# Output rows of the first expert stage: stored in slot order and gathered by token, in place of a scatter by token

**Profile.** The page is one execution under the profiler, slowest core; times in us unless marked ns, Lnnn a source line. Parts: engine busy times, 40 slices in busy tenths (PEclk is TensorE's granted clock), DMA queues, the critical chain, the costliest instruction groups (busy, mean ns, idle before and its releaser), DMA issues.

```text
span 337.0 us, 7582 instructions
## 1 busy us (share of the span) xinstructions
PE 263.9 (78%) x2414; PEld 195.1 (58%) x2415; DVE 215.0 (64%) x629; ACT 145.3 (43%) x347; POOL 180.8 (54%) x289
## 2 busy tenths in 40 slices
PE   2847699898806938995999999999976499998840
PEld 1837599787703514542555555554656389887740
DVE  3388366555449977763578787888488546655425
ACT  3590244333204940253467576677634034433310
POOL 2300777777714211274558777778621477777740
PEclk9999599999965975558589999999997589999995
DMA  7980111112140578763102211000201121112218
GB/s 232 411 309 2 39 55 54 54 54 47 49 140 1 149 217 258 227 206 130 43 9 92 86 46 66 7 3 3 64 3 53 25 54 52 56 47 50 54 45 244
DMA packets 32531, 31.45 MB, mean 93 GB/s; under 512 B 3121, under 2 KB 28082, under 8 KB 32498
## 3 DMA queue, kind: packets, MB, share of 16 engines
q1 hardware_dynamic: 29494, 24.96, 22.8%
q0 software_dynamic: 2944, 6.04, 7.0%
q10 hardware_dynamic: 60, 0.02, 0.0%
HBM read 18.36 MB, written 12.45 MB: 91 GB/s over the span
## 4 chain that ended last, share of the span: by engine, by line
PE 44%; DVE 17%; POOL 15%; DMA 11%; issue 9%; ACT 2%; SPq 2%; ACTq 0%; DVEq 0%; POOLq 0%
POOL y_d L432 8%; POOL arena L426 7%; PE bank L1117 6%; PE bank L1211 5%; DVE mh L938 5%; PE bank L1217 5%; PE bank L1275 5%; PE bank L1128 4%; DMA arena<-xn_d,tok_g 4%; PE bank L1090 3%; PE bank L1297 3%; PE bank L1233 3%; PE bank L1066 2%; DMA ks<-sp_d 2%; DVE x L874 2%
## 5 line engine op out<-in xcount | busy, mean ns | idle before, releaser
L636 ACT ACTIVATE arena<-bank 128x512 f32<-128x512 f32 x96 | 56.1, 599 | 39.1 <-PE bank L1233 38.9
L426 POOL DMA_INDIRECT arena<-xn_d,tok_g x46 | 45.7, 994 | 41.2 <-DVE tok_s L817 27.8
L1117 PE MATMUL bank<-xsT,arena 128*128 128x128 f32 x368 | 53.5, 291 | 1.7 <-ACT xsT L545 1.4
L432 POOL DMA_INDIRECT y_d<-ys_sb,tok_s x46 | 45.4, 987 | 16.2 <-issue 11.3
L1128 PE MATMUL bank<-experts,arena 128*128 x368 | 51.2, 282 | 0.1
L1117 PEld LDWEIGHTS bank<-xsT,arena 128*128 128x128 f32 x368 | 47.1, 200 | 5.7 <-ACT xsT L545 2.6
L938 DVE TENSOR_REDUCE mh<-bank 128x2 f32<-128x512 f32 x64 | 42.3, 686 | 11.6 <-PE bank L1217 11.3
L493 POOL TENSOR_SCALAR_AFFINE_SELECT arena<-arena 128x512 f32<-128x512 f32 x64 | 40.4, 636 | 13.4 <-ACT arena L636 12.5
L1128 PEld LDWEIGHTS bank<-experts,arena 128*128 128x128 f32 x368 | 44.6, 191 | 2.0 <-issue 0.9
L551 ACT ACTIVATE arena<-bank,arena 128x128 f32<-128x128 f32 x92 | 28.8, 364 | 39.2 <-PE bank L1117 39.2
L1211 PE MATMUL bank<-cb 64*128 64x128 bf16 (+1 forms) x192 | 34.9, 273 | 13.0 <-DMA ks<-sp_d 5.7
(11 more groups left out here) (117 smaller groups left out, 385.1 us busy)
## 6 DMA issues: line engine op xcount, KB each, us to landing
sp_d<-spl SPq DMA_DIRECT2D x32, 192.0 KB, 3.9
experts<-in_experts SPq DMA_DIRECT2D x8, 578.0 KB, 9.6
qz<-sp_d SPq DMA_DIRECT2D x16, 192.0 KB
ks<-sp_d SPq DMA_DIRECT2D x16, 192.0 KB
xn_d<-xn SPq DMA_DIRECT2D x8, 256.0 KB, 4.6
arena<-y_d SPq DMA_DIRECT2D x8, 256.0 KB, 3.4
x<-in_x SPq DMA_DIRECT2D x4, 256.0 KB, 4.7
out<-x SPq DMA_DIRECT2D x4, 256.0 KB, 2.4
```

Of the source, the lines that this page charges most:

```text
L426: pool.indirect_dma_start(xs_sb[:, t % RING, :], None, xn_d[:, :], bass.IndirectOffsetOnAxis(ap=tok_g[:, t:t + 1], axis=0)).then_inc(e_xs[ ...
L432: pool.indirect_dma_start(y_d[:, :], bass.IndirectOffsetOnAxis(ap=tok_s[:, t:t + 1], axis=0), ys_sb[:, t % OUT, :], None).then_inc(e_st[f] ...
L636: act.activation(pT[:, g % 2, u, :], bank[2 + u % 2][:, :], ACT.Exp, scale=SCALE).then_inc(a_e, 1)
L1117: mm = pe.matmul(bank[2 + 2 * (k % 2) + c // 2][:, (c % 2) * P:(c % 2 + 1) * P], ew[:, k % WRING, c * P:(c + 1) * P], xsT[:, k % 2, :], st ...
```

**Old kernel.**

| | before |
|---|---|
| time, median of 3 runs | 338.54 us (336.02 to 744.76) |
| profiled execution, its own time | 338.95 us |
| its span in the profile | 337.0 us |
| mean granted TensorE clock | 0.874 of full |
| busy PE / DVE / ACT / POOL | 263.9 / 215.0 / 145.3 / 180.8 us |
| gathers of both expert stages (L426, POOL) | 46, mean 994 ns, 45.7 us |
| scatters of both expert stages (L432, POOL) | 46, mean 987 ns, 45.4 us |
| share of the chain that ended last: scatters / gathers on POOL | 8% / 7% |
| combine of quad 0: four of L874; statistics: four of L701, four of L705 | 1.14; 0.87 and 0.38 us |

**Computes.**

```python
def experts(x):                                # x = layernorm(...), 2048 x 128
    probs = softmax(x @ w_gate + b_gate)       # 8 experts
    e, p = argmax(probs), max(probs)
    y = relu(x @ W1[e] + b1[e]) @ W2[e] + b2[e]    # 128 -> 512 -> 128
    return y * p
x = x + 0.5 * experts(layernorm(x))
x = x + attention(layernorm(x))                # RMS norm, 16 heads of 8, causal, residual on the normed x
x = x + 0.5 * experts(layernorm(x))
```

**Modification.** In the first expert stage each output tile is now stored as it stands, in slot order, by SyncE. GpSimd issues no scatters there. VectorE works out, in a new function `row_places`, the slot of each token as a row number, while the tiles run. After the last store has landed, GpSimd issues sixteen gathers, one for each tile of tokens, with the calculations of the normalisation's scale (`ln_scale`) between them, and VectorE's combine waits on them: by single tile in quad 0, by quad behind it. VectorE's order in the quads changes too: the last quad's combine and statistics come behind the first quad's v. The second expert stage keeps its scatters and its four loads. The new constant `C_J` holds 0, 128, 256, ...; declarations of tiles and semaphores are left out below.

```diff
@@ -102,7 +103,8 @@
     c[:, C_BEFORE:C_BEFORE + P] = np.where(e_ < i[:, None] // NT, NOTOK * e_ + P * j_, 1e9)
     c[:, C_TOK:C_TOK + NT] = P * np.arange(NT) - NOTOK + i[:, None]
     c[:, C_J0] = i % NT == 0
-    c[:, C_SELF:C_END] = P * np.arange(NS) + i[:, None]
+    c[:, C_SELF:C_J] = P * np.arange(NS) + i[:, None]
+    c[:, C_J:C_END] = P * np.arange(NT)
     return c
...
@@ -336,11 +351,17 @@
                         sp.wait_ge(ln_xa[2 * f], q + 1 if f == 0 else q - 1)
                     sp.dma_start(tok_view(xn_d, q), xn[:, 4 * q:4 * q + 4, :]).then_inc(xn_st[f], 16)
-            def y_loads(f):
+            def sorted_stores():
+
+                for t in range(NS):
+                    sp.wait_ge(e_yc[0], t + 1)
+                    sp.dma_start(ysort_d[t * P:(t + 1) * P, :], ys_sb[:, t % OUT, :]).then_inc(e_st[0][t % OUT], 16)
+
+            def y_loads():
                 for k in range(OUT):
-                    sp.wait_ge(e_st[f][k], 16 * ((NS - k + OUT - 1) // OUT))
+                    sp.wait_ge(e_st[1][k], 16 * ((NS - k + OUT - 1) // OUT))
                 for q in range(NQ):
-                    sp.dma_start(yg[:, 4 * q:4 * q + 4, :], tok_view(y_d, q)).then_inc(y_ld[f][q], 16)
+                    sp.dma_start(yg[:, 4 * q:4 * q + 4, :], tok_view(y_d, q)).then_inc(y_ld[q], 16)
             def split_stores(*seqs):
...
@@ -376,7 +397,7 @@
                         "s i n -> s (i n)"), mT[12 * j:12 * j + 12, half, :]).then_inc(a_m[half], 16)
             xn_stores(0)
-            y_loads(0)
+            sorted_stores()
             sp.wait_ge(static_s, STK + 2)
             split_stores(0, 1)
             stack_load(0)
...
@@ -428,9 +449,9 @@
                                             ).then_inc(e_xs[f][t % RING], 16)
                 def scatter(t):
-                    pool.wait_ge(e_yc[f], t + 1)
+                    pool.wait_ge(e_yc[1], t + 1)
                     pool.indirect_dma_start(y_d[:, :], bass.IndirectOffsetOnAxis(ap=tok_s[:, t:t + 1], axis=0),
-                                            ys_sb[:, t % OUT, :], None).then_inc(e_st[f][t % OUT], 16)
+                                            ys_sb[:, t % OUT, :], None).then_inc(e_st[1][t % OUT], 16)
                 pool.wait_ge(xn_st[f], 16 * NQ)
                 if f == 0:
...
@@ -442,15 +463,32 @@
                 for t in range(NS):
                     if t + AHEAD < NS:
                         gather(t + AHEAD)
-                    scatter(t)
+                    if f == 1:
+                        scatter(t)
             pool.wait_ge(cst_s, 16)
             for q in range(NQ):
                 ln_scale(0, q)
             expert_tiles(0)
-            for q in range(NQ):
-                ln_scale(1, q)
+            def y_gathers(q, first=0, last=4):
+
+                for t in range(4 * q + first, 4 * q + last):
+                    pool.indirect_dma_start(yg[:, t, :], None, ysort_d[:, :],
+                                            bass.IndirectOffsetOnAxis(ap=sloti[:, t:t + 1], axis=0)
+                                            ).then_inc(y_row[t] if q == 0 else y_quad[q - 1], 16)
+            pool.wait_ge(r_tok[0], 4)
+            for k in range(OUT):
+                pool.wait_ge(e_st[0][k], 16 * ((NS - k + OUT - 1) // OUT))
+            y_gathers(0)
+            y_gathers(1)
+            ln_scale(1, 0)
+            y_gathers(2)
+            ln_scale(1, 1)
+            y_gathers(3, 0, 2)
+            ln_scale(1, 2)
+            y_gathers(3, 2, 4)
+            ln_scale(1, 3)
             def residual(b, op):
...
@@ -805,6 +843,9 @@
                                   ).then_inc(r_sel[f], 1)
                 dve.tensor_scalar(sel[:, :], cst[:, C_TJ:C_TJ + NS], begp[:, :], None, ALU.is_equal
                                   ).then_inc(r_sel[f], 1)
+                if f == 0:
+                    dve.tensor_tensor(cnt[:, :], count, cst[:, C_E16:C_E16 + NE], ALU.subtract).then_inc(r_ch[0], 1)
+                    chained[0] += 1
                 dve.tensor_tensor(sh[:, :, :], lg[:, :, :], mx[:, :].unsqueeze(2).broadcast_to((P, NT, NE)),
                                   ALU.subtract).then_inc(r_sh[f], 1)
                 dve.wait_ge(r_tp[f], 1)
...
@@ -812,10 +853,29 @@
                 dve.wait_ge(r_tp[f], 2)
                 dve.tensor_scalar(tok_g[:, :], bank[6][:, 0:NS], float(NOTOK), None, ALU.add).then_inc(r_tok[f], 1)
-                chain(f, dve.scalar_tensor_tensor(pad[:, :], bank[6][:, 0:NS], 0.0, cst[:, C_SELF:C_END],
+                chain(f, dve.scalar_tensor_tensor(pad[:, :], bank[6][:, 0:NS], 0.0, cst[:, C_SELF:C_J],
                                                   ALU.is_equal, ALU.mult))
                 dve.scalar_tensor_tensor(tok_s[:, :], bank[6][:, 0:NS], float(NOTOK), pad[:, :], ALU.add, ALU.add
                                          ).then_inc(r_tok[f], 1)
+
+            def row_places():
+
+                j_row = cst[:, C_J:C_J + NT].unsqueeze(1).broadcast_to((P, NE, NT))
+                dve.wait_ge(r_ch[0], chained[0])
+                chain(0, dve.scalar_tensor_tensor(cnt[:, :], cst[:, C_E16:C_E16 + NE], 1.0 - P, cnt[:, :],
+                                                  ALU.mult, ALU.add))
+                chain(0, dve.tensor_tensor(gtj[:, :, :], cnt[:, :].unsqueeze(2).broadcast_to((P, NE, NT)), j_row,
+                                           ALU.is_gt))
+                chain(0, dve.tensor_reduce(ntl[:, :], gtj[:, :, :], AX.X, ALU.add))
+                dve.wait_ge(one_s, 1)
+                chain(0, dve.tensor_tensor_scan(endt[:, :], ones8[:, :], ntl[:, :], 0.0, ALU.mult, ALU.add))
+                chain(0, dve.tensor_tensor(endt[:, :], endt[:, :], ntl[:, :], ALU.subtract))
+                chain(0, dve.tensor_tensor(shift[:, :], endt[:, :], cst[:, C_E16:C_E16 + NE], ALU.subtract))
+                chain(0, dve.tensor_tensor(moved[:, :, :], shift[:, :].unsqueeze(1).broadcast_to((P, NT, NE)),
+                                           onehot[:, :, :], ALU.mult))
+                chain(0, dve.tensor_reduce(movedf[:, :], moved[:, :, :], AX.X, ALU.add))
+                dve.scalar_tensor_tensor(sloti[:, :], movedf[:, :], float(P), slotf[:, :], ALU.mult, ALU.add
+                                         ).then_inc(r_tok[0], 1)
             def probabilities(f):
                 dve.wait_ge(r_ex[f], 1)
...
@@ -859,6 +919,8 @@
                 dve.wait_ge(e_all, 16 * NE)
                 for t in range(WRING):
                     weights(t, t)
+                if f == 0:
+                    row_places()
                 relu(0, 0, 0)
                 for k in range(RING):
                     step(k, 0, k)
...
@@ -869,12 +931,18 @@
                     step(t, NS // RING, t % RING, do_w=t + WRING < NS, do_h=t + 1 < NS)
             def combine(f, q):
-                dve.wait_ge(y_ld[f][q], 16)
+                if f == 1:
+                    dve.wait_ge(y_ld[q], 16)
+                elif q > 0:
+                    dve.wait_ge(y_quad[q - 1], 64)
                 for t in range(4 * q, 4 * q + 4):
+                    if f == 0 and q == 0:
+                        dve.wait_ge(y_row[t], 16)
                     i1 = dve.scalar_tensor_tensor(x[:, t, :], yg[:, t, :], pr[:, t:t + 1], x[:, t, :],
                                                   ALU.mult, ALU.add)
                 i1.then_inc(comb[f], 1)
+            dve.memset(ones8[:, :], 1.0).then_inc(one_s, 1)
             ln_stats(0, 0)
             ln_stats(0, 1)
             dve.wait_ge(w_sum, 1)
...
@@ -943,16 +1011,22 @@
                                       bank[n % 2][:, :].rearrange("p (h n) -> p h n", h=4), AX.X, ALU.max
                                       ).then_inc(a_mx, 1)
-            for q in range(NQ):
+            for q in range(3):
                 combine(0, q)
                 ln_stats(1, q)
                 if q > 0:
                     ln_apply(1, q - 1)
             quad_rest(0)
+            quad_v(0)
+            combine(0, 3)
+            ln_stats(1, 3)
+            quad_split3(0)
+            ln_apply(1, 2)
+            quad_rest(1)
+            quad_v(1)
             ln_apply(1, 3)
-            quad_v(0)
-            quad_split3(0)
-            for q in range(1, NQ):
+            quad_split3(1)
+            for q in range(2, NQ):
                 quad_rest(q)
                 quad_v(q)
                 quad_split3(q)
...
```

More of the change, by code:

```diff
@@ L76 @@
 C_SELF = C_J0 + 1
-C_END = C_SELF + NS
+C_J = C_SELF + NS
+C_END = C_J + NT
 FLOOR = 1.5 * 2.0 ** 30
@@ L164, in build @@
         lane = sb("lane", [P, NT])
+        cnt = sb("cnt", [P, NE])
+        gtj = sb("gtj", [P, NE, NT])
+        ntl = sb("ntl", [P, NE])
+        endt = sb("endt", [P, NE])
+        shift = sb("shift", [P, NE])
+        ones8 = sb("ones8", [P, NE])
+        moved = sb("moved", [P, NT, NE])
+        movedf = sb("movedf", [P, NT])
+        sloti = sb("sloti", [P, NT], U32)
         full = sb("full", [P, P])
@@ L210, in build @@
```

(8 more changed lines are left out.)

**Estimate beforehand.** GpSimd's commands paced the old loop; freeing it gains about 7.4 us, but sixteen serial gathers delay quad 0's split and the scores, so 338.5 + 4.5 = 343 us, range 337 to 349.

**Outcome.** Change in run time: +1.2%.

| | before | after |
|---|---|---|
| time, median of 10 runs | 337.94 us | 341.24 us |
| ratio to before, 95% interval | | 1.0118 [1.0072, 1.0164] |
| profiled execution, its own time | 338.95 us | 340.32 us |
| its span | 337.0 us | 338.6 us |
| mean granted TensorE clock | 0.874 | 0.875 |

The ratio is over the fast executions alone, those within 1.5% of the fastest of the same kernel, so it is not the quotient of the two medians.

What follows compares the result with a forecast made beforehand.

Steps and rivals of the forecast that it cites:

- The tile loop: First expert stage without scatters: runs at TensorE's 1.90 us a tile, rows in memory near 87.3 us against 94.7.
- VectorE's new calculation of row numbers: First expert stage, row_places on VectorE: should hide in the first tile's slow weights phase.
- The queue of gathers: GpSimd behind the loop: 16 x 1.28 = 20.5 us plus about 3.4 us for four scale calculations; sixteenth starts near 111.
- The landing of a gather: Behind the loop: a gather lands up to 3.6 us after its start, the eighth near 99, the sixteenth near 114.
- VectorE's order: Last quad's combine (1.14) and statistics (0.87 + 0.38) precede quad 0's split, done near 118 us instead of 113.40.
- the load of the first stack: Before the attention: the scores start behind this load, at 126.40 us before, near 131 after the change.
- The way to the other side: About 334 us if gathers land without queueing, first stack's load shrinks from 13 us to about 5, and VectorE keeps up.
- everything behind shifts: All work behind the scores' start comes 4.5 us later: 338.5 + 4.5 = 343 us.

**Why the prediction was right.**

**Main cause.** The change is slower because SyncE can store the first quad's split only 3.95 us later (116.62 us instead of 112.67), and the whole attention waits behind that store. When the old kernel, with its scatters and plain loads, had only its split of quad 0 moved later, so that the store went out at 116.59, it took 340.29 us, 1.37% more than before; the change takes 341.24 us, 1.18% more. For the old kernel with the later split the interval is 0.4 to 2.3% more, from four executions, and 1.0 us of its later store was there before the moved step. In the other direction, with the change and only that split moved ahead, the store went out at 113.52 and the kernel took 336.27 us, no slower than before. The 3.95 us are made up of three parts, read from the two traces:

- The rows are in memory 7.9 us earlier (86.74 us instead of 94.68), since the tile loop no longer waits for GpSimd.
- From there until TensorE gets the normalised quad 0 it takes 15.7 us instead of 8.9, so 6.8 us are lost: the first eight gathers go out one by one, and VectorE normalises quad 0 only behind quad 1's statistics.
- From there to the first store it takes 14.2 us instead of 9.1, so 5.1 us more are lost: VectorE takes the last quad's combine and statistics first, and these wait for the sixteenth gather, which starts at 110.72 us.

With the gathers replaced by plain loads (the return to token order left out) the kernel took 332.66 us, 2% less than before. With the gathers kept and the scatters put back into the loop it took 350.01 us.

**The tile loop** was sized at 1.90 us a tile and an end near 87.3 us: 1.89 us and 86.74 were measured. The forecast that VectorE's new calculation of row numbers would cost nothing held too, as far as the trace shows: it runs in 35.67 to 37.94 us, and TensorE's first product of the stage ends only at 38.00 (35.91 + 2.09). The Trainium skill, "DMA: Bandwidth & Descriptors", section "Issuing engine by pattern", gives plain loads and stores to SyncE and indirect ones to GpSimd. The trace bears out the choice for the stores: SyncE issued one in 0.32 us, where GpSimd needs 0.99 + 0.30 us for a scatter.

**The queue of gathers** was sized at 16 x 1.28 us plus about 3.4 us for the scale calculations, with the sixteenth starting near 111 us and landing near 114. It started at 110.72 and landed at 113.26. That it came out so near is in part luck. The sum, 87.3 + 20.5 + 3.4 = 111.2, is where all sixteen gathers and four calculations end; ahead of the sixteenth gather stand only fifteen and three, which by the same terms makes 109.1. Against that, each scale calculation put 1.3 to 1.5 us between two gathers, where 0.85 had been taken, and the first gather started only 0.8 us after the last store had landed. The landing of a gather was over-sized: up to 3.6 us was taken from the tile loop, and 2.54 was measured; a gather's issue was a little shorter as well, 1.25 us. The Trainium skill, "Perfetto Trace Analysis", section "DMA Instruction — SWDGE (GPSIMD)", says that the end of such an instruction in the profile is the end of writing its descriptors, not that of the transfer. The trace agrees: the row of the last gather on GpSimd has 0.95 us, and its data came 2.54 us after its start.

**VectorE's order** was the step that carried the forecast: quad 0's split stands behind the last quad's combine and statistics, done near 118 us instead of 113.40. It was done at 117.34, and the scores started at 130.99, forecast near 131. Moving only that split ahead of the combine took the time from 341.24 to 336.27 us, so what the change loses hangs on the place of one step. In the traces 3.7 of these 5 us are the earlier third step of the attention; 1.4 us lie behind it, at a granted clock of 1.00 instead of 0.97.

**What the prediction did not see** is why the split matters so much. It named the load of the first stack. But SyncE works through the stores and loads of four stacks (the stacked operands of a sequence) in one order, some 10 us a stack, and behind them stands the load of the row maxima that the attention's third step (of sixteen, two for each sequence) needs. They were copied 5 us before SyncE came to them (145.70 and 151.07 before, 150.57 and 155.90 after), and TensorE waited for them, 3.6 us up to 157.02 before and 3.5 us up to 161.73 after. The profile shows no releaser for this wait. It follows from the program, where the step waits only for this load, for VectorE and for ScalarE, and from the trace, where those two stood idle for TensorE meanwhile (4.5 and 4.1 us before, 4.3 and 3.9 after). With the split moved ahead, the first maximum of the scores came only 1.3 us earlier, but the load went out 3.9 us earlier and the step started 3.7 us earlier, without a wait. In all seven kernels run, with first stores from 106.90 to 124.72 us, that step came 43.9 to 45.9 us behind the first store.

**The way to the other side** that the prediction named, a first stack that loads in 5 us instead of 13, did not come about: from the end of quad 0's split to the scores it took 13.6 us after the change (117.34 to 130.99) and 13.0 before.

**The last step, "everything behind shifts"** by 4.5 us to 343 us, was the one mis-sized: the medians differ by 3.3 us. In the two profiled executions the third step started 4.7 us later and the span was only 1.6 us longer. The rest is in the stretch behind that step: 70.6 us to the start of the last row maximum before (157.02 to 227.58), 66.9 after (161.73 to 228.64), at these granted clocks (busy us of each engine with its instructions, then TensorE's clock, DMA share and GB/s), before:

```profile
157.00:226.00 69.00, 67.85 (x924) 38.56 (x928) 52.00 (x96) 44.73 (x92) 48.68 (x113) 0.90 0.14 49
```

and after:

```profile
162.00:227.00 65.00, 63.44 (x924) 36.16 (x924) 51.97 (x96) 44.45 (x92) 48.59 (x113) 0.98 0.15 52
```

TensorE did the same 924 instructions in both, and was granted 0.98 of full speed instead of 0.90, that is, less time at 1.2 GHz among that at 2.4. The seven traces bear this out: the stretch from the third step to the last row maximum took 65.5 us at a granted clock of 1.00, 66.9 to 67.0 at 0.97, 69.3 at 0.92 and 70.5 to 70.6 at 0.90. So in the two profiled executions the shift itself held, and the stretch with the higher clock gave 3.7 us of it back. No run held the clock fixed, so that the same lies behind the medians is argued and not shown.

**What to carry to other kernels.**

Work that is taken off a loop and put behind it has to be priced by what waits for its last piece: sixteen gathers in one queue cost little each, but the sixteenth stood ahead of the first quad's split in an engine that works in order. Ask of each engine in order which step the next stage waits for, and put that step ahead of anything that waits for a late transfer. Ask the same of a queue of DMAs: a small load that stands behind long ones, here the row maxima behind four stacks, ties the next stage to the start of the whole queue. Find the marker that the time really follows, here the first store of the split, by moving it alone; the first result of the next stage looked like it and was not.

**What the runs showed of the hardware.**

- GpSimd's indirect gathers back to back took 0.94 us each with 0.30 us between them, and landed 2.5 us after their start in the median (2.4 to 3.0).
- A 64 KB store issued by SyncE landed in 1.6 us in the median, a scatter of as many bytes by GpSimd in 2.3 us.
- TensorE's granted clock was 0.58 of full speed between 84 and 102 us after the change, where it was busy for 0.46 of 18 us, and 0.74 from 102 to 112 us. The first quad's q and k products, in the latter stretch, took 3.46 us, those of the second quad 1.99. Before, the clock was 0.65 from 102 to 112 us, and the products took 3.78 and 1.98 us.
- In the first 10 us of the attention's third step the granted clock was 0.50 in two kernels (before; scatters put back), which is 1.2 GHz throughout, 0.58 in one, 0.81 to 0.83 in three, and 1.00 in the one where TensorE had not waited. The length of the wait ahead of it does not tell them apart: 2.1 to 3.6 us in the first three, 3.0 to 4.1 us in the next three.
